# A decoder of cross attention, low-rank FFN and mixture of experts: the first attention's output bias moved from TensorE to GpSimd, with a new order of the pieces

### What does this kernel compute?

```python
# x, ctx: (32, 128, 128), float32
x = x + tanh(g_xattn[0]) * attn0(ctx, ctx, layernorm(x))   # per token: 16 heads attend to 16 heads, 8 wide
x = x + tanh(g_ffn[0])   * ffn0(layernorm(x))              # base product + one of four low-rank products
x = x + tanh(g_xattn[1]) * attn1(layernorm(x), ctx, mask)  # 8 heads of 64 over the tokens of the context
x = x + tanh(g_ffn[1])   * moe(layernorm(x))               # 8 experts, top 2, capacity 20 per sequence and expert

def attn0(values, keys, query):
    v, k, q = values @ Wv.T + bv, keys @ Wk.T + bk, query @ Wq.T + bq
    scores = einsum('bshd,bsgd->bshg', q, k) * 8 ** -0.5
    out = einsum('bshg,bsgd->bshd', softmax(scores), v)
    return out.reshape(B, S, 128) @ Wo.T + bo              # bo: the bias of this change
```

### What was edited?

Before, `y0` is two products into the same PSUM tile: the output product, and ones times the bias rows (the bias is kept in bf16 parts, scaled by the gate). After, `y0` is one product. The bias, scaled by the gate, stands in a 128x128 f32 tile `bo_all`, and a new piece `xb` on GpSimd adds it to x in place, for each of the 32 sequences, behind the first normalisation of that sequence (`xn_a`). No other piece moves to another engine and none is added. But the order of pieces within a step is another on every engine, as are lags, PSUM banks, semaphore names, and which pieces have an EARLY or LATE place. The diff, cut to its core:

```diff
+        bo_all = sb("bo_all", [P, P])
...
         @block.gpsimd
+                if live(t, "xb"):
+                    k = t - LAG["xb"]
+                    if k == 0:
+                        pool.wait_ge(S["su_scale"], signalled("su_scale", 0))
+                    pool.wait_ge(S["xn_a"], signalled("xn_a", k))
+                    nc.gpsimd.tensor_tensor(X[:, k, :], X[:, k, :], bo_all[:, :], ALU.add)
...
         @block.tensor
                 if live(t, "y0"):
                     k = t - LAG["y0"]
...
-                    biased(PB["y0"][:, 0:P], "bo0", o0T[:, k % 2, :], wo0[:, :]).then_inc(S["y0"], 1)
+                    mm(PB["y0"][:, 0:P], o0T[:, k % 2, :], wo0[:, :], start=True, stop=True).then_inc(S["y0"], 1)
...
         @block.vector
                 if live(t, "su_scale"):
...
-                    ts(bias32[:, at:at + w], bias32[:, at:at + w], tg[:, 0:1], None, ALU.mult)
+                    ts(bo_all[:, :], bias32[:, at:at + w], tg[:, 0:1], None, ALU.mult).then_inc(S["su_scale"], 1)
```

More of the change, by code:

```diff
@@ new lines, in step @@
+                if live(t, "xnT"):
+                    k = t - LAG["xnT"]
+                    act.wait_ge(S["lnT"], signalled("lnT", k))
+                    on = [n for n in range(3) if 0 <= k - LN_LAG[n] < B]
+                    if on:
+                        lo, hi = on[0], on[-1] + 1
+                        last = nc.scalar.copy(xnT[:, k % 2, lo:hi, :], PB["ln"][:, lo * P:hi * P].rearrange("p (s n) -> p s n", n=P))
+                    if 0 <= k - LN_LAG[3] < B:
+                        if k == LN_LAG[3]:
+                            act.wait_ge(S["su_late"], 1)
+                        last = nc.scalar.activation(xnT[:, k % 2, 3, :], PB["ln"][:, 3 * P:4 * P], ACT.Identity,
+                                                    bias=ln_gain[:, 1:2], scale=ln_gain[:, 0:1])
+                    last.then_inc(S["xnT"], 1)
+                    if k == 0:
+                        act.dma_start(pack_h[:, :], a["pack_h"]).then_inc(d_h, 16)
+                        act.dma_start(pack_b[:, :], a["pack_b"]).then_inc(d_b, 16)
@@ new lines, in step @@
+                if live(t, "p0"):
+                    k = t - LAG["p0"]
+                    act.wait_ge(S["nmx"], signalled("nmx", k))
+                    for c in range(4):
+                        last = nc.scalar.activation(p1[:, 0, c, :], PB["s1_0"][:, c * P:(c + 1) * P], ACT.Exp,
+                                                    bias=nmx1[:, k % 2, 0 + c:1 + c], accum_out=sm1[:, 0 + c:1 + c])
+                    last.then_inc(S["p0"], 1)
+                if live(t, "p1"):
+                    k = t - LAG["p1"]
+                    for c in range(4):
+                        last = nc.scalar.activation(p1[:, 1, c, :], PB["s1_1"][:, c * P:(c + 1) * P], ACT.Exp,
+                                                    bias=nmx1[:, k % 2, 4 + c:5 + c], accum_out=sm1[:, 4 + c:5 + c])
+                    last.then_inc(S["p1"], 1)
@@ new lines, in step @@
+                if live(t, "p1", EARLY):
+                    k = t - EARLY["p1"]
+                    for c in range(4):
+                        last = nc.scalar.activation(p1[:, 1, c, :], PB["s1_1"][:, c * P:(c + 1) * P], ACT.Exp,
+                                                    bias=nmx1[:, k % 2, 4 + c:5 + c], accum_out=sm1[:, 4 + c:5 + c])
+                    last.then_inc(S["p1"], 1)
+                if live(t, "e3h3c"):
+                    k = t - LAG["e3h3c"]
+                    act.wait_ge(S["e0h3"], signalled("e3h3", k))
+                    nc.scalar.activation(hT[:, k % 2, 3, 0:160], PB["e3h3"][:, 0:160], ACT.Relu, bias=b1s[:, k, 3:4]).then_inc(S["e0h3c"], 1)
@@ new lines, in step @@
+                if live(t, "p0", LATE):
+                    k = t - LATE["p0"]
+                    act.wait_ge(S["nmx"], signalled("nmx", k))
+                    for c in range(4):
+                        last = nc.scalar.activation(p1[:, 0, c, :], PB["s1_0"][:, c * P:(c + 1) * P], ACT.Exp,
+                                                    bias=nmx1[:, k % 2, 0 + c:1 + c], accum_out=sm1[:, 0 + c:1 + c])
+                    last.then_inc(S["p0"], 1)
+                if live(t, "vc"):
+                    k = t - LAG["vc"]
+                    act.wait_ge(S["v"], signalled("v", k))
+                    nc.scalar.copy(v1[:, k % 3, :], PB["v"][:, :]).then_inc(S["vc"], 1)
@@ new lines, in step @@
+                if live(t, "p1", LATE):
+                    k = t - LATE["p1"]
+                    for c in range(4):
+                        last = nc.scalar.activation(p1[:, 1, c, :], PB["s1_1"][:, c * P:(c + 1) * P], ACT.Exp,
+                                                    bias=nmx1[:, k % 2, 4 + c:5 + c], accum_out=sm1[:, 4 + c:5 + c])
+                    last.then_inc(S["p1"], 1)
+                if live(t, "e0yc"):
+                    k = t - LAG["e0yc"]
+                    act.wait_ge(S["e0y"], signalled("e0y", k))
+                    nc.scalar.activation(yT[:, 0:8, k, :], PB["e0y"][:, 0:160].rearrange("p (b s) -> p b s", s=CAP), ACT.Identity, bias=b2c[:, k:k + 1]).then_inc(S["e0yc"], 1)
@@ L1099, in step @@
             def step(t):
-                if live(t, "e1h0"):
-                    k = t - LAG["e1h0"]
+                if live(t, "c0m"):
+                    k = t - LAG["c0m"]
+                    pe.wait_ge(S["idx"], signalled("idx", k + 27))
+                    for c in range(4):
+                        last = mm(PB["c0m"][k % 2][:, (c // 2) * P:(c // 2 + 1) * P], combT[:, 2 * (k) + c // 2, c % 2, :], ys[:, k % 2, c, :],
+                                  start=(c % 2 == 0), stop=(c % 2 == 1))
+                    last.then_inc(S["c0m"], 1)
@@ new lines, in step @@
+                if live(t, "e3h2"):
+                    k = t - LAG["e3h2"]
+                    if k >= 1:
+                        pe.wait_ge(S["e0h2c"], signalled("e3h2c", k - 1))
+                    mm(PB["e3h2"][:, 0:160], w1s[:, (24 + k) % W_HELD, 2 * P:3 * P], bufT[:, k, 0:160], start=True, stop=True).then_inc(S["e0h2"], 1)
+                if live(t, "pT0"):
+                    k = t - LAG["pT0"]
+                    pe.wait_ge(S["pn0"], signalled("pn0", k))
+                    pe.wait_ge(S["p1"], signalled("p1", k))
+                    for c in range(4):
+                        last = nc.tensor.transpose(PB["pT0"][:, c * P:(c + 1) * P], p1[:, 0, c, :], ident[:, :])
+                    last.then_inc(S["pT0"], 1)
@@ new lines, in step @@
+                if live(t, "pT0", EARLY):
+                    k = t - EARLY["pT0"]
+                    pe.wait_ge(S["pn0"], signalled("pn0", k))
+                    pe.wait_ge(S["p1"], signalled("p1", k))
+                    for c in range(4):
+                        last = nc.tensor.transpose(PB["pT0"][:, c * P:(c + 1) * P], p1[:, 0, c, :], ident[:, :])
+                    last.then_inc(S["pT0"], 1)
+                if live(t, "e3h1"):
+                    k = t - LAG["e3h1"]
+                    if k >= 1:
+                        pe.wait_ge(S["e0h1c"], signalled("e3h1c", k - 1))
+                    if k >= 6:
+                        pe.wait_ge(S["c0f"], signalled("c2f", k - 6))
+                    mm(PB["e3h1"][:, 0:160], w1s[:, (24 + k) % W_HELD, 1 * P:2 * P], bufT[:, k, 0:160], start=True, stop=True).then_inc(S["e0h1"], 1)
@@ new lines, in step @@
+                if live(t, "e3y"):
+                    k = t - LAG["e3y"]
+                    pe.wait_ge(S["e0h0c"], signalled("e3h0c", k))
+                    if k <= 0:
+                        pe.wait_ge(S["c0ys"], signalled("c1ys", k + 2))
+                    if k >= 1:
+                        pe.wait_ge(S["e3yc"], signalled("e3yc", k - 1))
+                    for c in range(HC):
+                        last = mm(PB["e3y"][:, 0:160], w2s[:, (24 + k) % W_HELD, c, :], hT[:, k % 2, c, 0:160], start=(c == 0), stop=(c == HC - 1))
+                    last.then_inc(S["e0y"], 1)
@@ L1117, in step @@
+                if live(t, "pT0", LATE):
+                    k = t - LATE["pT0"]
+                    pe.wait_ge(S["pn0"], signalled("pn0", k))
+                    pe.wait_ge(S["p1"], signalled("p1", k))
+                    for c in range(4):
+                        last = nc.tensor.transpose(PB["pT0"][:, c * P:(c + 1) * P], p1[:, 0, c, :], ident[:, :])
+                    last.then_inc(S["pT0"], 1)
+                if live(t, "pT1", EARLY):
+                    k = t - EARLY["pT1"]
                     pe.wait_ge(S["pn1"], signalled("pn1", k))
-                    if k >= 11:
-                        pe.wait_ge(S["e0h3c"], signalled("e0h3c", k - 11))
@@ new lines, in step @@
+                if live(t, "c2m"):
+                    k = t - LAG["c2m"]
+                    pe.wait_ge(S["c0ys"], signalled("c2ys", k))
+                    pe.wait_ge(S["e0h1c"], signalled("e3h1c", k + 5))
+                    for c in range(4):
```

(121 more changed lines are left out.)

2625 lines of the change are left out of this document (1200 added, 1425 removed), and 54 rows, old and new, of tables (BANK, EARLY, LAG, LATE).

### What does the profiler show before the change?

One profiled execution on the slowest core, in us unless ns is written; L12 is line 12 of the kernel. 1 busy time (PEld: TensorE's weight loads), 2 busy tenths in 40 slices (PEclk: granted clock), 3 DMA queues, 4 the chain that ended last, 5 costly groups with the idle time before them and its releaser, 6 DMA issues.

```text
span 512.8 us, 11754 instructions
## 1 busy us (share of the span) xinstructions
PE 458.8 (89%) x3750; PEld 380.2 (74%) x3750; DVE 432.0 (84%) x1370; ACT 405.2 (79%) x1482; POOL 351.2 (68%) x447
## 2 busy tenths in 40 slices
PE   2546887898998889999999999999999989999996
PEld 1335666666666767888888888888888867888996
DVE  5998898999999999999999999999999986552323
ACT  2233887888888889999999999999999888866452
POOL 5356887888888888888888888888888851121000
PEclk9995998999999999999999999999999999999999
DMA  7400010000011100111110111111131001125562
GB/s 203 110 1 3 5 42 7 6 6 7 7 47 47 49 7 2 47 48 47 47 53 8 48 48 47 48 48 47 47 89 43 2 1 53 53 62 169 178 167 62
DMA packets 37356, 25.79 MB, mean 50 GB/s; under 512 B 3600, under 2 KB 32944, under 8 KB 37168
## 3 DMA queue, kind: packets, MB, share of 16 engines
q1 hardware_dynamic: 36432, 23.19, 15.9%
q10 hardware_dynamic: 864, 1.87, 1.1%
HBM read 22.95 MB, written 2.10 MB: 49 GB/s over the span
## 4 chain that ended last, share of the span: by engine, by line
PE 55%; DVE 17%; ACT 15%; POOL 6%; issue 4%; DMA 1%; SPq 0%; DVEq 0%
PE psum L1352 5%; PE psum L1225 5%; PE psum L1260 4%; PE psum L1442 4%; POOL rstd L542 3%; PE psum L1242 2%; PE psum L1305 2%; ACT pT L999 2%; ACT pT L1024 2%; PE psum L1409 2%; PE psum L1304 2%; PE psum L1574 2%; DVE mv L2118 2%; ACT xn L965 2%; ACT p L871 1%
## 5 line engine op out<-in xcount | busy, mean ns | idle before, releaser
L485 POOL TENSOR_TENSOR prod_qk<-qkv 128x1024 f32<-128x1024 f32 x24 | 49.8, 2073 | 14.9 <-ACT qkv L787 14.9
L644 POOL TENSOR_TENSOR prod_qk<-qkv 128x1024 f32<-128x1024 f32 x24 | 50.0, 2081 | 0.0
L871 ACT ACTIVATE p<-psum,nmx 128x128 f32<-128x128 f32 x112 | 39.6, 365 | 5.9 <-DVE nmx L1993 4.4
L881 ACT ACTIVATE p<-psum,nmx 128x128 f32<-128x128 f32 x112 | 40.4, 399 | 0.0
L1768 DVE TENSOR_REDUCE psum<-prod_qk 128x128 f32<-128x1024 f32 x28 | 34.1, 1218 | 0.0
L515 POOL TENSOR_TENSOR prod_av<-e,qkv 128x512 f32<-128x512 f32 x28 | 31.0, 1108 | 1.7 <-ACT e L816 1.7
L542 POOL TENSOR_TENSOR rstd<-var,minus_half 128x4 f32<-128x4 f32 (+1 forms) x30 | 30.2, 1005 | 2.4
L1352 PEld LDWEIGHTS psum<-kT,qT 64*128 64x128 f32 x384 | 23.3, 187 | 9.1 <-ACT qT L748 9.1
L1993 DVE TENSOR_REDUCE nmx<-psum 128x8 f32<-128x1024 f32 x24 | 29.3, 1223 | 0.5
L1802 DVE TENSOR_REDUCE o<-prod_av 128x64 f32<-128x1024 f32 x24 | 29.0, 1209 | 0.7 <-POOL prod_av L572 0.7
L1902 DVE TENSOR_REDUCE psum<-prod_qk 128x128 f32<-128x1024 f32 x24 | 29.3, 1219 | 0.1
(11 more groups left out here) (456 smaller groups left out, 1772.5 us busy)
## 6 DMA issues: line engine op xcount, KB each, us to landing
w1s<-in_W SPq DMA_DIRECT2D x32, 256.0 KB, 2.8
w2s<-in_W SPq DMA_DIRECT2D x32, 256.0 KB, 3.2
ctx_ring<-in_ctxT SPq DMA_DIRECT2D x32, 64.0 KB, 1.8
out<-o_out SPq DMA_DIRECT2D x16, 128.0 KB, 1.8
x_all<-in_x SPq DMA_DIRECT2D x4, 448.0 KB, 4.5
pack_b<-in_pack_b ACTq DMA_DIRECT2D x1, 1025.0 KB, 6.7
pack_a<-in_pack_a ACTq DMA_DIRECT2D x1, 279.5 KB, 3.0
bufT<-in_biases ACTq DMA_DIRECT2D x1, 192.0 KB, 3.9
```

The lines of the kernel that those rows point to most:

```text
L485: nc.gpsimd.tensor_tensor(pqk, qv, kv, ALU.mult).then_inc(S["qkb"], 1)
L644: nc.gpsimd.tensor_tensor(pqk, qv, kv, ALU.mult).then_inc(S["qka"], 1)
L871: last = nc.scalar.activation(p1[:, 0, c, :], PB["s1_0"][:, c * P:(c + 1) * P], ACT.Exp, bias=nmx1[:, k % 2, 0 + c:1 + c], accum_out=sm1[: ...
L881: last = nc.scalar.activation(p1[:, 1, c, :], PB["s1_1"][:, c * P:(c + 1) * P], ACT.Exp, bias=nmx1[:, k % 2, 4 + c:5 + c], accum_out=sm1[: ...
```

### How long did it take before?

| | before |
|---|---|
| time, median of 3 runs | 516.11 us (515.3 to 517.82) |
| profiled execution: its own time / span in the profile | 516.22 / 512.8 us |
| TensorE products, busy | 458.8 us, 89% |
| VectorE, busy | 432.0 us, 84% |
| ScalarE, busy | 405.2 us, 79% |
| GpSimd, busy | 351.2 us, 68% |
| mean granted clock of TensorE | 0.983 |

### What did the forecast say?

TensorE was taken to bound the kernel from about 180 us, with VectorE fuller between 120 and 180 us. The sum was 516.1 - 1.4 (bias product off TensorE) - 1 (new order) = 513.7 us, range 505 to 521 us.

### What happened to the run time?

Change in run time: +0.88%.

The changed kernel took 520.48 us (median of 5 runs, 518.98 to 524.96) against 516.11 us before: a ratio of 1.0088, 95% interval 1.005 to 1.0125. It is slower by 0.5 to 1.25%. The prediction was 513.7 us, faster; its range of 505 to 521 us holds the measured time, on the side of the opposite sign.

What follows compares the result with a forecast made beforehand.

Steps and rivals of the forecast that it cites:

- the order at -1 us: New order of pieces: changes only waits, no amount of work; about -1 us, with a wide spread.
- TensorE bounds the kernel from 180 us on, VectorE before: TensorE busy 59.81 of 60 us between 300 and 360 us; VectorE fuller between 120 and 180 us, 58.40 against 53.51.
- The removed product: Bias product off TensorE, 32 in all: 0.06 us each, 1.9 us at most, perhaps 1.4 us where TensorE is the limit.
- The addition takes 0.41 us of GpSimd: 128x128 addition per sequence on GpSimd: 0.41 us, fits in 1.0 us idle per sequence before one line; cost nothing.
- the same ring of work: In the middle: values, output product, updates of x, statistics, rstd, normalisation, seen unchanged, so the order about -1 us.
- The stated way to slower: New order, or addition ahead of GpSimd's rstd, makes each sequence wait 0.2 us more: 6.4 us less 1.4, giving 521 us.

### Why was the prediction wrong?

The main cause of the slower time is the new order of the pieces, not the bias that was moved. (Ratios are to the kernel before, run again each time.) With the new order and the bias left on TensorE the kernel took 520.13 us (ratio 1.008, 1.0054 to 1.0106); with the order of before and the bias on GpSimd it took 514.4 us (0.9986, 0.9963 to 1.0009); with the new order and no bias at all 519.79 us (1.007, 1.0045 to 1.0094). The prediction had put the order at -1 us; it cost about 4 us, and that is the step that failed. That the measured time lies just inside the predicted range is luck.

The start of VectorE's maximum over the second attention's scores, once per sequence, marks how far the kernel is; a step is the time between two of them.

Point by point:

- "TensorE bounds the kernel from 180 us on, VectorE before": this was read from busy time and is not borne out. In the old order, taking the bias product off TensorE shortened the steps before 205 us, where TensorE was the less busy engine, by 0.04 us each, those from 295 to 373 us as well, and the seven steps from 205 to 295 us not at all (0.02 us in all), though TensorE's row is 87.67 us busy of 88 there. What bounds that stretch stays open. For the loss it made no difference: the long middle from the 5th to the 26th sequence took 268.4 us before and 268.1 us after.
- "The removed product gives back 0.06 us per sequence, 1.9 us at most, 1.4 us where it counts": the sign was right and the size too large. Twenty steps of the middle became shorter by 0.6 us, 0.03 us per sequence, in the old order (255.4 to 254.8 us) and in the new one (255.8 to 255.2 us). Over 32 sequences that would be about 1 us, which the medians can't tell from nothing.
- "The addition takes 0.41 us of GpSimd and fits in its idle time": it took 0.456 us, in both orders, and with the addition left out of the changed kernel it took 519.79 instead of 520.48 us, less than the noise (ratios 1.007 and 1.0088, each within 0.4%). Right, as far as can be measured.
- "The order changes no amount of work, only waits; the same ring of work is there, so about -1 us, with a wide spread": the middle had the same length. What wasn't looked at was what runs on GpSimd while VectorE runs each of its small instructions. VectorE's work didn't stay what it was: with the same 1370 instructions it was busy for 436.5 instead of 432.0 us. The copy that casts two expert numbers per token took 0.16 us in the old order, where it mostly came between two GpSimd instructions, just behind rstd; in the new order it comes while GpSimd multiplies, and there it took 0.46 us, up to 1.02 us, and ended with GpSimd's instruction. At 418 us that held back p and left TensorE idle for 1.43 us, and TensorE came back at its lower clock for 3.4 us. The wait cost 0.8 us of that step and the clock 1.0 us: the step took 13.4 us; 12.4 us with the bias on TensorE, where the same wait came but the clock stayed up; and 11.6 us without the wait. The step to the 5th sequence, where the copy took 0.97 us, took 13.4 us with the wait and 12.7 us without. In the steps from there to 207 us, where the copy took 0.4 to 0.5 us, the wait cost nothing: they took 12.6 us with it and without it. A scaling with source and result in SBUF took 0.80 us instead of 0.23 us in the same way, and its step 13.8 instead of 12.9 us. With the copy replaced by a reduction over one element and the scaling read from PSUM, neither waited, and the new order had a ratio of 1.000 (0.9973 to 1.0028; 515.43 us) instead of 1.0088, 4.5 us less; the six steps of the last sequences took 72.8 instead of 75.4 us, less than the 73.6 us of before. That these waits cost those steps is shown.
- The stated way to slower, 0.2 us more per sequence in every sequence, gave 521 us, close to the time by another road: the steps of the middle didn't grow by that much, and in the profiled execution the loss came in a few places: 1.6 us up to the 5th sequence, 1.8 us over the last six, 0.8 us in the experts' end, 2.0 us at a late store.

The Trainium skill, page "SBUF — State Buffer", section "Who interferes with whom", says that VectorE's copy, cast and tensor_scalar within SBUF can take a port pair that is shared with GpSimd, that whoever comes second blocks until the other has finished, and that tensor_reduce never does. By that rule the copy waits as it does here, and the trace agrees: 1.02 us for the copy and 0.10 us for the reduction at the same place behind the same GpSimd instruction, 0.80 us for the scaling from SBUF and 0.23 us from PSUM. It doesn't agree everywhere: a copy that started inside GpSimd's rstd, 0.36 us before that ended, took 0.17 us.

What stays open: the same two replacements made the order of before faster as well, 512.31 us (ratio 0.993, 0.9904 to 0.9956), as its early copies had waited too. So the replacements won 0.9% in the new order and 0.7% in the old one, and the waits are not most of what sets the two apart: with the replacements in both, the orders still differ by 0.7% (3.1 us between the medians). Of this difference no run shows the place. In the two profiles the new order is 1.2 us longer up to the 5th sequence and 0.8 us over the next eight steps (100.9 against 100.1 us), and then 0.5 us shorter over the rest of the middle and 0.8 us shorter over the last six steps; their spans differ by 0.6 us, not by 3.1.

The start is where executions differ most. Two kernels in the new order that do the same up to 379 us (one has the copy replaced, the other the scaling too) reached the 5th sequence after 107.0 and 104.0 us; the six profiles of the new order took 104.0 to 107.7 us, the four of the old one 102.8 to 105.0 us. The clock goes with it: between 54 and 104 us TensorE was at its lower level for 6.8 to 10.2 us in the profiles of the new order and for 0 to 3.4 us in those of the old one. Whether the lower clock lengthens the start there or follows from its idle time was not tried. The changed kernel had it in both of the stretches below, the kernel before in one (PEclk is the third number from the right; first the changed kernel, then before):

```profile
66.00:80.00 14.00, 11.68 (x88) 9.07 (x87) 11.52 (x32) 10.72 (x40) 11.15 (x14) 0.88 0.02 6
80.00:94.00 14.00, 11.20 (x88) 8.91 (x87) 12.59 (x38) 10.20 (x36) 10.45 (x13) 0.88 0.02 6
```

```profile
66.00:80.00 14.00, 11.19 (x95) 8.64 (x94) 12.59 (x39) 11.95 (x47) 11.37 (x13) 1.00 0.14 39
80.00:94.00 14.00, 11.58 (x87) 9.07 (x85) 12.33 (x36) 9.75 (x35) 10.45 (x12) 0.88 0.02 7
```

The order of the transfers is not behind the start: with SyncE's order exchanged the 5th sequence came at 106.5 us with the new compute order and at 105.0 us with the old one. Which pieces make the start longer was not tried. A store near the end landed 2 us late in two of the six profiles of the new order; as the median is 520.13 us with the bias on TensorE, whose profile doesn't have it, and 520.48 and 519.79 us in the two kernels whose profiles do, it doesn't explain the loss.

The end of the changed kernel, where VectorE waits 2.30 us for a store, and that of the new order with the bias on TensorE, where it waits 0.29 us:

```profile
515.78 0.61 DVE L1897 SCALAR_TENSOR_TENSOR o_out<-psum,rs_all,x_all 128x128 f32<-128x128 f32 x2 [2.30 <-DMA out<-o_out]
```

```profile
515.62 0.61 DVE L1891 SCALAR_TENSOR_TENSOR o_out<-psum,rs_all,x_all 128x128 f32<-128x128 f32 x2 [0.29 <-DMA out<-o_out]
```

### What carries over to other kernels?

When a change comes with another order of work, price the order by itself, and first in the start and the end, where no steady ring hides a wait; here the named change was worth about 0.1%, less than the noise, and the order 0.8 to 1.0%. Profile the same stretch more than once before you explain a microsecond in the start by one profile. A full busy row doesn't show that an engine is the limit. A small VectorE instruction whose row shows two lengths at one shape may be waiting: look at what GpSimd runs at that moment, and give it a form that does not wait (a source in PSUM, a reduction over one element) or another place. Try such a repair in the kernel before as well, for it may win there too, as it did here with 3.3 us, and then it explains less of the difference than it seems.

### What did the runs show of the hardware?

- VectorE's copy of two numbers per partition waited for a GpSimd multiplication of 128x512 that was running: in the changed kernel 27 copies that started 0.11 to 0.73 us behind its start ended 0.02 to 0.03 us behind its end. One that started 0.04 us behind its start took 0.16 us (at 97.0 us of the kernel before). It did not wait for a GpSimd power of 128x3: at 415.53 us of the kernel before it took 0.17 us in the middle of rstd, which ran from 415.03 to 415.89 us. Whether the operation or the smaller shape makes the difference, no run shows.

```profile
415.03 0.86 POOL L542 TENSOR_TENSOR rstd<-var,minus_half 128x3 f32<-128x3 f32 x1
...
415.53 0.17 DVE L2229 CAST idxf<-idx 128x2 f32<-128x2 uint32 x1
```

- VectorE's reciprocal from SBUF to SBUF did not wait where the scaling right behind it did: 0.19 us at 381.5 us, then 0.80 us, both while GpSimd's multiplication ran (381.39 to 382.50 us).
- At 418 us of the changed kernel, where TensorE had been busy for 0.59 of 2.00 us, its granted clock fell from 1.00 to the lower level for 3.4 us. In the new order with the bias on TensorE it had been busy for 0.56 of 2.00 us at the same place, and the clock stayed at 1.00.
- A product of bf16 rows with 128 columns behind an f32 product shows 0.22 us in its row and starts 0.06 us ahead of the next one, and taking it out gave 0.04 us per step in fourteen steps of the old order and 0.00 us in seven.
